# Stage one of a GNN layer with routed experts: aggregations and projections in blocks

### Which function is being tuned?

```python
def gnn(x, adj, W, b):                       # x: 16 batches of 512 tokens, 256 wide
    mi, mj = x @ W[:, :256].T, x @ W[:, 256:].T
    deg = adj.sum(axis=1)                    # adj: 512 x 512
    return deg[None, :, None] * (mi + b) + einsum('ij,bjo->bio', adj, mj)

x = x + gnn(layernorm(x), adj, W, b)
z = layernorm(x)
e = argmax(z @ Wg + bg)                      # one of 8 experts for each token
x = x + relu(z @ W1[e] + b1[e]) @ W2[e] + b2[e]     # W1: 256 x 512, W2: 512 x 256
```

### What was edited?

TensorE does the four aggregations of batch s-1, then the four projections of batch s, then the ranks of batch s-1. VectorE chooses for batch s-1 in the same step, between the low parts of the second and the third tile, and finds the slots at the head of the next step. GpSimd scatters batch s-2 in two halves, with the power for batch s-1 between them. The loop has 16 steps on TensorE instead of 17, on VectorE 16 instead of 18, on GpSimd 16 and the last scatters instead of 19. In the opening, the first two j-projections stand ahead of the degrees, the i-projections of batch 0 behind the branch; the branch is turned so that the usual case (no large entries) is the first; the splitting of the adjacency moves wholly to ScalarE, which also sums the sizes and centres one half of the weights; the warming matmuls become wide bfloat16 ones (`warm`); three small loads move from ScalarE's queue to behind the adjacency on SyncE's. In the passage, 24 warming matmuls stand ahead of the last ranks (16 ahead of each of two before), and 68 start with the table instead of 22 that wait for two row tiles.

The diff, cut to the TensorE, ScalarE, VectorE and GpSimd orders:

```diff
@@ -397,16 +403,23 @@
                         pe.matmul(bank, ones_r[:], gw_h[:, 2, 0:TILE], start=True, stop=True)
 
 
-            pe.wait_ge(s_ident, 1)
-            keep_busy(10, idle_ps, early=True)
+            def warm(n):
+
+                for _ in range(n):
+                    pe.matmul(warm_ps, ones_b[:], ones_b[:].unsqueeze(1).to_broadcast([P, NT, P]), start=True, stop=True)
+
+            pe.wait_ge(s_ones_b, 1)
+            warm(7)
             pe.wait_ge(s_wg, 16)
             pe.wait_ge(s_ones, 4)
             for k in range(KD):
                 m = pe.matmul(wg_mean_ps, mean_f[:], wg_sb[:, k, :], start=(k == 0), stop=(k == KD - 1))
             m.then_inc(s_wgm, 1)
+            warm(5)
+            pe.wait_ge(s_ident, 1)
             pe.wait_ge(s_wgc, 1)
-            pe.wait_ge(s_gwc, 4)
             for c in (2, 3, 0, 1):
+                pe.wait_ge(s_gwc[1 - c // KD], KD)
                 for o in range(KD):
                     pe.matmul(gwt_ps[c][:, 0:E], gw_c[:, o, c * P:(c + 1) * P], wg_c[:, o, :],
                               start=(o == 0), stop=(o == KD - 1))
@@ -417,39 +430,58 @@
             for o in range(KD):
                 m = pe.matmul(bias_gate_ps, gb_w[:, o, :], wg_c[:, o, :], start=(o == 0), stop=(o == KD - 1))
             m.then_inc(s_gbg, 1)
-            pe.wait_ge(s_adjh, NT)
-            for j in range(NT):
-                pe.matmul(deg_row_ps[:], ones_r[:], adj_h[:, j, :], start=(j == 0), stop=False)
-            pe.wait_ge(s_adjl, NT)
-            for j in range(NT):
-                m = pe.matmul(deg_row_ps[:], ones_r[:], adj_l[:, j, :], start=False, stop=(j == NT - 1))
-            m.then_inc(s_dps, 1)
-            pe.wait_ge(s_degr, 1)
-            for i in range(NT):
-                m = pe.transpose(deg_col_ps[:, i * 32:(i + 1) * 32], deg_row[:, i * P:(i + 1) * P], ident[0:32, 0:32])
-            m.then_inc(s_dct, 1)
-            pe.wait_ge(s_big, 3)
-            pe.matmul(big_ps, big[:, 2:3], ones_f[:], start=True, stop=True).then_inc(s_bigp, 1)
-
-            def proj(b, t):
+            warm(4)
+
+            def degrees_high():
+                pe.wait_ge(s_adjh, NT)
+                for j in range(NT):
+                    pe.matmul(deg_row_ps[:], ones_r[:], adj_h[:, j, :], start=(j == 0), stop=False)
+
+            def degrees_low():
+                pe.wait_ge(s_adjl, NT)
+                for j in range(NT):
+                    m = pe.matmul(deg_row_ps[:], ones_r[:], adj_l[:, j, :], start=False, stop=(j == NT - 1))
+                m.then_inc(s_dps, 1)
+
+            def degrees_across():
+                pe.wait_ge(s_degr, 1)
+                for i in range(NT):
+                    m = pe.transpose(deg_col_ps[:, i * 32:(i + 1) * 32], deg_row[:, i * P:(i + 1) * P], ident[0:32, 0:32])
+                m.then_inc(s_dct, 1)
+
+            def count_large():
+                pe.wait_ge(s_big, 3)
+                pe.wait_ge(s_gb, 1)
+                pe.matmul(big_ps, big[:, 2:3], ones_f[:], start=True, stop=True).then_inc(s_bigp, 1)
+
+            def proj_j(b, t):
                 n = NT * b + t
-                tokens = slice(t * P, (t + 1) * P)
                 if t == 0:
                     pe.wait_ge(s_xtl, b + 1)
                 if n == 0:
+                    pe.wait_ge(s_gwl, KD)
+                if n >= 2:
+                    pe.wait_ge(s_mjl, n - 1)
+                products(b, t, pj_ps[t % 2][:, 0:GX], KD, GX).then_inc(s_pj, 1)
+
+            def proj_i(b, t):
+                n = NT * b + t
+                if n == 0:
                     pe.wait_ge(s_gwl, 2 * KD + 1)
-                for bank, done, s_done, freed, width, first in ((pj_ps[t % 2], s_pj, s_pj, s_mjl, GX, KD),
-                                                               (pi_ps[t % 2], s_pi, s_pi, s_xg, GX + E, 0)):
-                    if n >= 2:
-                        pe.wait_ge(freed, n - 1)
-                    k = 0
-                    for d in range(KD):
-                        for xpart, gws in ((xt_h, (gw_h, gw_l)), (xt_l, (gw_h,))):
-                            for gw in gws:
-                                m = pe.matmul(bank[:, 0:width], xpart[b % 2][:, d, tokens], gw[:, first + d, 0:width],
-                                              start=(k == 0), stop=(k == 3 * KD - 1))
-                                k += 1
-                    m.then_inc(done, 1)
+                if n >= 2:
+                    pe.wait_ge(s_xg, n - 1)
+                products(b, t, pi_ps[t % 2][:, 0:GX + E], 0, GX + E).then_inc(s_pi, 1)
+
+            def products(b, t, bank, first, width):
+                tokens = slice(t * P, (t + 1) * P)
+                k = 0
+                for d in range(KD):
+                    for xpart, gws in ((xt_h, (gw_h, gw_l)), (xt_l, (gw_h,))):
+                        for gw in gws:
+                            m = pe.matmul(bank, xpart[b % 2][:, d, tokens], gw[:, first + d, 0:width],
+                                          start=(k == 0), stop=(k == 3 * KD - 1))
+                            k += 1
+                return m
 
             def agg(b, i, parts):
                 n = NT * b + i
@@ -488,29 +520,44 @@
                 m.then_inc(s_rank, 1)
 
             def steps(parts):
-                for s in range(1, B + 2):
+                for s in range(1, B + 1):
                     for t in range(NT):
-                        if s < B:
-                            proj(s, t)
-                        if t == 2 and 2 <= s < B:
-                            ranks(s - 2)
-                        if s <= B:
-                            agg(s - 1, t, parts)
-                    if s >= B:
-                        keep_busy(16, idle_ps)
-                        ranks(s - 2)
-
-            for t in range(NT):
-                proj(0, t)
+                        agg(s - 1, t, parts)
+                    if s < B:
+                        for t in range(HALF):
+                            proj_j(s, t)
+                            proj_i(s, t)
+                        for t in range(HALF, NT):
+                            proj_j(s, t)
+                        for t in range(HALF, NT):
+                            proj_i(s, t)
+                    else:
+                        keep_busy(24, idle_ps)
+                    ranks(s - 1)
+
+            def first_batch(parts):
+                proj_j(0, 2)
+                degrees_across()
+                proj_j(0, 3)
+                for t in range(NT):
+                    proj_i(0, t)
+                steps(parts)
+
+            proj_j(0, 0)
+            proj_j(0, 1)
+            degrees_high()
+            warm(5)
+            count_large()
+            degrees_low()
             pe.wait_ge(s_bigi, 1)
             pe.wait_ge(s_const, CONSTS)
             large = pe.value_load(big_i[0:1, 0:1], min_val=0, max_val=P)
             hold(pe)
 
-            with pe.If(large > 0):
-                steps([0, 1])
+            with pe.If(large < 1):
+                first_batch([0])
             with pe.Else():
-                steps([0])
+                first_batch([0, 1])
 
             pe.wait_ge(s_seen, 2 * B)
             pe.wait_ge(s_slot, 2 * B)
@@ -555,8 +602,7 @@
                         if c == KH - 1:
                             m.then_inc(s_yp, 1)
 
-            pe.wait_ge(s_rt, 32)
-            keep_busy(22)
+            keep_busy(68)
             transpose_rows(0)
             with pe.Fori(0, E // 2) as pair:
                 counts = tiles_of(pe, pair)
...
+            evict_j(0, 0)
+            evict_j(0, 1)
+            act.wait_ge(s_dps, 1)
+            act.activation(deg_row[:], deg_row_ps[0:32, :], ACT.Copy).then_inc(s_degr, 1)
+            evict_j(0, 2)
+            act.activation(deg_w[:], deg_row_ps[:], ACT.Copy).then_inc(s_degw, 1)
+            evict_j(0, 3)
             high_x(1)
             act.wait_ge(s_const, CONSTS)
-            for s in range(B):
-                for t in range(NT):
-                    evict(s, t)
-                    if t == 0 and 2 <= s + 1 < B:
-                        high_x(s + 1)
-                    if t == 1:
-                        number_tokens(s)
+            for t in range(NT):
+                evict_i(0, t)
+            number_tokens(0)
+            for s in range(1, B):
+                if s + 1 < B:
+                    high_x(s + 1)
+                for t in range(HALF):
+                    evict_j(s, t)
+                    evict_i(s, t)
+                for t in range(HALF, NT):
+                    evict_j(s, t)
+                for t in range(HALF, NT):
+                    evict_i(s, t)
+                number_tokens(s)
...
+            low_mj(0, 0)
+            low_mj(0, 1)
             dve.wait_ge(s_dct, 1)
             dve.tensor_copy(deg[:].unsqueeze(2), deg_col_ps[:, 0:NT * 32].rearrange("p (t n) -> p t n", n=32)[:, :, 0:1]).then_inc(s_deg, 1)
-            dve.wait_ge(s_bigp, 1)
-            dve.tensor_copy(big_i[:], big_ps).then_inc(s_bigi, 1)
```

(180 more changed lines are left out.)

### Where does the old version spend its time?

The page is one execution under the profiler, slowest core; times in us unless marked ns, Lnnn a source line. Parts: engine busy times, 40 slices in busy tenths (PEclk is TensorE's granted clock), DMA queues, the critical chain, the costliest instruction groups (busy, mean ns, idle before and its releaser), DMA issues.

```text
span 474.3 us, 12219 instructions
## 1 busy us (share of the span) xinstructions
PE 429.6 (91%) x3437; PEld 418.2 (88%) x3438; DVE 326.6 (69%) x828; ACT 245.3 (52%) x599; POOL 321.5 (68%) x357
## 2 busy tenths in 40 slices
PE   8579999999999999950999999999999999999991
PEld 8369999999999999950999989999989999899991
DVE  2855987888888888671277776766757787577550
ACT  2254434554444444211576657767656765576660
POOL 3053468988889898875177777767767767677662
PEclk9998999999999999995899999999999999999997
DMA  6662243344444441122364625325235252222110
GB/s 204 252 227 89 91 134 135 135 139 168 173 169 146 143 138 47 46 90 92 92 197 129 200 89 171 112 74 189 72 94 171 76 167 87 67 89 67 43 41 4
DMA packets 40204, 57.48 MB, mean 121 GB/s; under 512 B 4718, under 2 KB 28910, under 8 KB 40176
## 3 DMA queue, kind: packets, MB, share of 16 engines
q1 hardware_dynamic: 28032, 33.75, 22.7%
q0 software_dynamic: 6624, 16.92, 9.9%
q10 hardware_dynamic: 5520, 6.45, 4.2%
HBM read 38.07 MB, written 20.35 MB: 123 GB/s over the span
## 4 chain that ended last, share of the span: by engine, by line
PE 31%; POOL 23%; DMA 16%; issue 15%; DVE 6%; POOLq 4%; SPq 2%; ACT 1%; DVEq 0%; ACTq 0%
DMA rt<-expert_rows 13%; PE ao_ps L470 11%; PE pj_ps L449 9%; PE pi_ps L449 8%; POOL res L1055 8%; POOL out L1035 5%; POOL hl_ L1050 4%; POOL tok_early L1060 3%; DMA xin<-x 2%; POOL expert_rows L1011 2%; PE ao_ps L466 2%; DVE y L941 2%; DMA expert_rows<-filling 1%; POOLq L1047 1%; SPq L361 1%
## 5 line engine op out<-in xcount | busy, mean ns | idle before, releaser
L1035 POOL DMA_INDIRECT out<-y,tok x72 | 75.9, 1054 | 62.6 <-DVE y L941 50.7
L1011 POOL DMA_INDIRECT expert_rows<-x,slot_i x64 | 71.9, 1123 | 21.7 <-issue 20.4
L593 ACT ACTIVATE mj_h<-pj_ps,rs 128x264 fp32r<-128x264 f32 x64 | 30.9, 483 | 79.8 <-PE pj_ps L449 53.0
L675 ACT ACTIVATE hr<-pj_ps,b_t 128x256 f32<-128x256 f32 x72 | 34.3, 476 | 72.0 <-PE pj_ps L538 68.5
L931 DVE TENSOR_TENSOR hl_<-hr,hh 128x256 fp32r<-128x256 f32 x108 | 46.1, 427 | 27.9 <-ACT hh L678 25.1
L470 PE MATMUL ao_ps<-mj_l,adj_h 128*128 128x264 f32 x256 | 65.1, 285 | 0.0
L470 PE MATMUL ao_ps<-mj_h,adj_h 128*128 128x264 f32 x256 | 65.0, 285 | 0.0
L1003 POOL TENSOR_TENSOR x<-xin,mi 128x528 f32<-128x528 f32 x32 | 42.8, 1336 | 19.3 <-ACT xin L602 19.1
L470 PEld LDWEIGHTS ao_ps<-mj_h,adj_h 128*128 128x128 f32 x256 | 48.3, 189 | 0.0
L470 PEld LDWEIGHTS ao_ps<-mj_l,adj_h 128*128 128x128 f32 x256 | 48.1, 188 | 0.0
L553 PE MATMUL ao_ps<-ew_h,hh 128*128 128x256 f32 x152 | 45.5, 300 | 1.6 <-POOL hl_ L1050 1.1
(11 more groups left out here) (183 smaller groups left out, 1436.7 us busy)
## 6 DMA issues: line engine op xcount, KB each, us to landing
rt<-expert_rows SPq DMA_DIRECT2D x38, 260.0 KB
xt<-x_t SPq DMA_DIRECT2D x16, 512.0 KB, 4.7
xin<-x SPq DMA_DIRECT2D x16, 512.0 KB, 3.6
stage<-L_ffn_W ACTq DMA_DIRECT2D x12, 512.0 KB
expert_rows<-filling SPq DMA_DIRECT2D x8, 260.0 KB, 2.9
stage<-L_ffn_W SPq DMA_DIRECT2D x4, 512.0 KB
out<-y,tok POOLq DMA_INDIRECT x72
stage<-adj_t SPq DMA_DIRECT2D x2, 512.0 KB, 11.5
```

The costliest lines, as they stand in the source:

```text
L675: act.activation(hr[:, c, :], h_ps[c], ACT.Relu, bias=b1_t[:, bass.ds(e * KH + c, 1)]).then_inc(s_hr, 1)
L1011: pool.indirect_dma_start(out=rows, out_offset=bass.IndirectOffsetOnAxis(ap=slot_i[b % 2][:, t:t + 1].bitcast(U32), axis=0), in_=x1[b % X1 ...
L1035: pool.indirect_dma_start(out=out_rows, out_offset=bass.IndirectOffsetOnAxis(ap=tokens.bitcast(U32), axis=0), in_=values, in_offset=None, ...
```

### How long did it take before?

| what | before |
|---|---|
| median of 3 runs (lowest, highest) | 474.5 us (474.18, 476.09) |
| the profiled execution's own time, its span | 476.05 us, 474.3 us |
| busy in the span: TensorE matmuls, VectorE, ScalarE, GpSimd | 429.6, 326.6, 245.3, 321.5 us |
| TensorE's granted clock over the execution | 0.972 of full speed |

### What did the forecast say?

The prediction took TensorE, busy throughout stage one, as the limit, so only the ends could shorten. From 474.5 us it took 6 us (opening) and 9 us (passage), added 5 us (middle): 464.5 us, 8 times in 10 between 457 and 471.

### Did it help?

Slower: a run takes 3.6% more time than it did.

The kernel got slower: 492.52 us (median of four runs, 490.0 to 493.68) against 475.29 us before (median of four), a ratio of 1.0363 with a 95% interval of 1.0302 to 1.0425. The profiled execution after took 490.0 us with a span of 488.3 us. One of the four runs before took 482.57 us, 1.8% above the fastest; without it the median before is 474.5 us and the ratio 1.038.

What follows compares the result with a forecast made beforehand.

Steps and rivals of the forecast that it cites:

- the opening: Start of the kernel up to the first aggregation, which was to come near 29.5 us: about 6 us saved.
- the passage: From batch 15's first aggregation to the first expert product: 5 us from earlier choosing, 4 us from earlier warming, together 9 us.
- the two ends: The opening and the passage, before and after the middle of stage one: 6 us and 9 us shorter.
- the middle: Stage one's steps between the ends: 11.1 us a step, 0.35 us more, over 15 steps 5 us back.
- The chain between choosing, power and low parts: Within a stage-one step: choosing, inverse deviation and scatters form one chain across VectorE and GpSimd, 0.35 us more a step.
- The way to the other side: In stage one: the chain stalls TensorE over 1 us a step, costing 15 us and more; kernel at 477 us.
- the chance of slower: Whole kernel: slower 0.08, against 0.84 for faster by over 0.5% and 0.08 for within 0.5%.

### Why was the prediction wrong?

The forecast was 464.5 us; 492.5 us was measured. It was a sum of three terms, of which those for the two ends had the right sign and that for the middle was over six times too small.

The main cause of the measured outcome is a collision that the new order brings about: VectorE's running count of chosen tokens, 0.17 us of work with both inputs in SBUF, now starts just after GpSimd's two additions of x and mi, which also have become neighbours, and it doesn't get through until both are over: 2.44 us in the median. All that VectorE does next in the step is late by that much, TensorE waits 1.7 us for a free bank, and a step takes 12.79 us instead of 10.76 us. In all 15 steps in which the count met an addition, it ended within 0.04 us of the end of the last one. With the count and the shift behind it moved to a place where GpSimd adds nothing, and nothing else changed, the kernel took 471.65 us, 0.8% less than before. With only the count's second input put into PSUM, the count took 0.16 us at its old place and the shift behind it, with both inputs in SBUF, took the wait (2.35 us); the kernel stayed at 487.2 us.

On this the Trainium skill, page "SBUF — State Buffer", section "Who interferes with whom", says: "A DVE instruction with two SBUF inputs contends with a GpSimd instruction that reads SBUF". This case's traces agree: 2.44 us with both inputs in SBUF, 0.16 us with one in PSUM.

Point by point:

- The middle was put at 11.1 us a step, 5 us in all; this is the term that failed, and the step in it was to take VectorE's 9.3 us and GpSimd's 9.7 us of busy time over into the new order as if an instruction's duration belonged to the instruction alone. It belongs to its neighbours on the other engine too. The fifteen steps took 32.9 us more. Fourteen steps at 12.79 instead of 10.76 us make 28.4 us of it. Most of the rest are the first step, 13.9 us from aggregation to aggregation, in which ScalarE waited 4.5 us for the transposed x of batch 2 before it took up batch 1's products; the last step, 14.0 us; and two falls of TensorE's clock, at 80 and at 107 us, to the lower of its two levels (a granted clock of 0.50, which is 1.2 GHz) for 3.4 us each. In the second, after a wait of 1.74 us, eight matmuls of an aggregation took 1.74 us instead of 0.98 us; the two steps around each fall took 1.4 us more than two others. The same wait stands in the other steps without such a fall (1.73 us at 145.45 us), so what set it off is open.
- The chain between choosing, power and low parts, which the forecast gave 0.35 us a step, is real and somewhat longer. With the count, the shift and VectorE's first variance all moved away from the additions a step took 11.32 us, 0.56 us over the 10.76 us, and the kernel 467.9 us. That this time lies in the forecast range of 457 to 471 us is partly luck: against the kernel before, its opening gave 12.6 us instead of the 6 us forecast, its passage 5.6 us instead of 9 us, and its fifteen steps took back 9.6 us instead of 5 us.
- The opening was to give 6 us and gave 12.2 us: step 1 started at 22.95 us instead of 35.12 us. The first projections started at 9.79 us, ahead of the adjacency work, and the turned branch let the next one follow at 17.08 us after a wait of 0.55 us, where TensorE had stood 3.4 us at the branch before. The transposed x, too, was there sooner: ScalarE split it from 6.46 us on instead of 10.39 us.
- The passage was to give 9 us and gave 6.7 us. The price of the branch seems to have moved here, though no run tests it: TensorE now jumps over the part for large entries at the end of stage one, and stands 3.5 us ahead of the totals with no wait that the profile shows. The 68 warming matmuls then ran from 233.68 to 243.39 us, while the rows landed and were normalised by 242.04 us, so they also held the first transposes by 1.2 us.
- The way to the other side was named with its size: a chain that stalls TensorE by over 1 us a step, and 477 us. The stall came, at 2 us a step, but for the larger part (1.5 us) not out of the chain; and the chance of slower, 0.08, was too low. Busy times could not show the collision, but single instructions in the trace of the kernel before did: next to one addition, one of its 16 is-equals for the chosen expert took 1.22 us instead of 0.19 us, by the timeline and by the view of its line.

```profile
51.77 1.32 POOL L1003 TENSOR_TENSOR x<-xin,mi 128x528 f32<-128x528 f32 x1 [2.19 <-ACT xin L602]
51.91 1.22 DVE L767 TENSOR_TENSOR chosen<-score,best 128x32 bf16<-128x32 f32 x1
```

```profile
L767 DVE TENSOR_TENSOR chosen<-score,best x16: 191/191/1224, 51.9 to 209.0; 128x32 bf16<-128x32 f32 x16
```

### What carries over to other kernels?

Before VectorE's or GpSimd's instructions change places, list for each of the two which instructions will stand side by side. A VectorE instruction with two SBUF inputs, however small, can last as long as the GpSimd additions beside it (0.17 us became 2.44 us); put one input in PSUM, or place it where GpSimd runs no such addition, and look at what follows it, since the next such instruction inherits the wait. Beside a power that had begun before it, the subtraction that makes the low part of x^T, with two SBUF inputs, kept its 1.2 us in 13 steps (with the count, the shift and the first variance all moved); beside a scatter the small instructions kept their length too, save for the few named below. In a profile, the sign is an engine that gets busier with fewer instructions: compare one line's lowest, median and highest duration between the two traces before looking for a longer chain. A highest duration far above the median shows the collision in the trace before the change already.

### What did the runs show of the hardware that was not expected?

- VectorE's instruction did not get in between two GpSimd additions: with the additions back to back it lasted until the end of the second (2.44 us, where one addition is 1.3 us). Where the count began only during the second addition it lasted 0.53 to 0.97 us, in four steps, and again ended with that addition.
- It is not only two inputs: with the running count moved away, a tensor-scalar over 4 numbers in each partition, with one input in SBUF and its output there, lasted 1.52 us beside the additions and 0.16 us away from them. The bn statistics, also with one input in SBUF, kept their length beside the same additions (1.32 us for two). The Trainium skill, page "SBUF — State Buffer", section "Who interferes with whom", counts `tensor_scalar` among the forms that can contend, when its operands meet the conditions of a two-port mode. The 1.52 us agree with that, though no run here shows in which mode this one ran.
- The wait goes both ways. In the opening of the kernel after, the low part of x^T (1.22 us, two SBUF inputs) started 0.03 us ahead of the two additions, and those took 3.65 us instead of 2.62 us; a scatter's issue that met such a low part took 1.68 us instead of 0.97 us, and did so in the kernel before as well (1.72 us at 120.91 us).
- In a few steps a VectorE instruction was stretched that started while a scatter was being issued, half a microsecond ahead of an addition (an is-equal of 0.19 us took 1.89 us and ended with it). What held it before the addition began is open.
